# Attention: the coarse weights are added into the fine ones on GpSimd, and the division moves ahead in VectorE's queue

## The chip, the cores and the metric

The kernel runs on one core of one Trainium2 chip. The metric is the device time of one execution in microseconds, taken as the median of several. TensorE (PE, with its weight loads as PEld), VectorE (DVE), ScalarE (ACT), GpSimd (POOL) and SyncE (SP) each work through a queue of their own, in the order of the program, and wait for one another by semaphores.

## The reference

`x` is 2 batches of 1024 tokens of 128 values, fp32. Four layers follow one another, each on the layer norm of `x` and added to `x`: a time-mixing attention, an expert feed-forward layer, a hierarchical attention (the part that is changed), and the same feed-forward layer again. The hierarchical attention has 16 heads of 64 values and blocks of 16 tokens. Level 0 is causal attention inside each block. For levels 1 to 5, q and k are averaged and v is summed over 2, 4, ... 32 tokens, and every second block looks at the block before it:

```python
for lvl, (ql, kl, vl) in enumerate(qkvs):
    ...
    S = S - S.max(-1, keepdims=True)
    A = jnp.exp(S)
    ...
    Ysum = Ysum + jnp.where(keep[None, :, None], y, 0.0)
    Asum = Asum + jnp.where(keep[None, :], Av, 0.0)
out = Ysum / (Asum + EPS)[..., None]
```

`y` are the weighted values of a level and `Av` the sums of its weights; a coarse level's result counts for one fine token in 2, 4, ... 32 (the last of each group). `out` is then projected by `w_out`.

## The kernel before

The changed stage lies between the two feed-forward layers. It works in 16 units (`UNITS`): 2 batches times 8 pairs of heads. A unit has 12 tiles of 128 columns: 8 fine ones (level 0) and 4 rough ones, in which levels 1 to 5 are packed. Its steps, with their lines:

- `project` (L1307, four matmuls of 512 columns), `project_last` (L1314, the packed levels 3 to 5 of q and k) and `values` (L1325, three banks) on TensorE; ScalarE copies each result out of PSUM (`drain`, L1462, L1466, L1467, L1470). These ten or so results and the output go through a ring of two PSUM banks.
- `coarsen` (L1600, L1603) on VectorE makes levels 1 and 2 of q and k.
- `scores` on TensorE (L1340 writes the mask, L1346 adds q times k), FINE and then ROUGH. Both write the same two banks, so the rough scores of a unit wait until VectorE has read the fine ones (`subbed`).
- `soften` on VectorE: maximum (L1563), subtraction (L1564), transpose into `b_e` (L1569). ScalarE takes the exponentials in place (`exponents`, L1477, L1481).
- `weighted` on TensorE: L1362 multiplies the weights with v into Y. L1370 sums the fine weights into Z by a matrix of ones, and L1378 adds the rough ones, 22 matmuls in the code and 44 instructions, to the columns of Z that `places` gives. Y lies in two banks and Z in two others.
- `copy_y` on ScalarE (L1487) takes Y out; `divide` on VectorE transposes Z (L1573), adds epsilon and takes the reciprocal (L1575, L1576) and transposes back (L1578); GpSimd multiplies both (L1656); `project_out` on TensorE (L1388) projects the product in two halves, and `gather_out` on VectorE (L1586) adds each half to `x_tok`.

The order is written out by hand, as a pipeline over units. In pass n, TensorE issues: `project(n+1)` four times, `scores(n, ROUGH)`, `project_last(n+1)`, `values(n+1)`, `weighted(n, FINE)`, `project_out(n-1)`, `weighted(n, ROUGH)`, `scores(n+1, FINE)`. VectorE issues: `soften(n, FINE)`, `divide(n-1)`, `soften(n, ROUGH)`, `gather_out(n-1)`, `coarsen(n+1)`. ScalarE issues: `copy_y(n-1)`, four drains of n+1, the fine exponentials of n, three drains, the rough exponentials, the last drain. GpSimd has the multiplication alone. SyncE loads the weights of unit n two units ahead.

Of the kernel before, what the change touches and what calls it, by code (L numbers as in the profile page):

```python
# [11 lines left out]
ALU = mybir.AluOpType  # L12
# [9 lines left out]
CHUNK = 512  # L22
# [61 lines left out]
def hybrid_block(nc, w, out):  # L84
    with ExitStack() as ctx:
# [1122 lines left out]
        for level in range(1, LEVELS + 1):  # L1208
# [2 lines left out]
            at += 0 if level == 1 else width  # L1211

        h = {n: sem("b_" + n) for n in (
            "shift xn xt x pooled packed packed_odd ready coarse proj drained scored subbed turned expd summed y_out z_out divided normed o "
            "acc").split()}
        w_in, wo_in, bias_in = [sem(f"b_w_in{r}") for r in range(2)], [sem(f"b_wo_in{r}") for r in range(2)], sem("b_bias_in")

        UNITS = BATCH * PAIRS
        IN = 8

        filled = []
        for n in range(-1, UNITS + 1):
# [45 lines left out]
        def places(r, i):  # L1268
            if i < 8:
                return [(slice(0, 64), lambda a: a[:, 64 * i:64 * i + 64])]  # L1270
            if i < 11:
                span, first = (2, 4 * (i - 8)) if i < 10 else (4, 0)
                return [(slice(0, 64), lambda a: a.rearrange("p (g c s) -> p g c s", c=32, s=span)
                         [:, first:first + 4, 16:32, span - 1])]
            found = [(slice(0, 32), lambda a: a.rearrange("p (g c s) -> p g c s", c=32, s=8)[:, :, 16:32, 7]),
                     (slice(32, 48), lambda a: a[:, 256 + 15:512:16])]
            if r == 1:
                found.append((slice(48, 64), lambda a: a[:, 31:512:32]))
            return found

        def last_place(r, i, cols):
            return i == TILES_B - 1 and cols.stop == (48, 64)[r]

        def b_pe(pe):
# [65 lines left out]
            def weighted(n, part):  # L1350
                rough = part == ROUGH
                e = chunk_of(b_e[n % 2], part)
                pe.wait_ge(h["expd"], 2 * n + rough + 1)
                pe.wait_ge(h["drained"], IN * n + (8 if rough else 7))
                if not rough:
                    after(pe, h["y_out"], n)
                for i in range(part.start, part.stop):
                    for head in range(2):
                        for r in range(2):
                            rows, out = slice(64 * r, 64 * r + 64), slice(64 * head, 64 * head + 64)  # L1360
                            for cols, place in places(r, i):
                                pe.matmul(place(Y[r][out]), b_v[n % 2][rows, i, out], e[rows, head, i - part.start, cols],  # L1362
                                          start=(i == 0), stop=last_place(r, i, cols))

                if not rough:
                    after(pe, h["z_out"], n)
                    for head in range(2):
                        for r in range(2):
                            rows, out = slice(64 * r, 64 * r + 64), slice(64 * head, 64 * head + 64)
                            mm = pe.matmul(Z[r][out], b_ones[rows], b_e[n % 2][rows, head * CHUNK:head * CHUNK + CHUNK],  # L1370
                                           start=True, stop=False)
                else:
                    for i in range(part.start, part.stop):
                        for head in range(2):
                            for r in range(2):
                                rows, out = slice(64 * r, 64 * r + 64), slice(64 * head, 64 * head + 64)
                                for cols, place in places(r, i):
                                    mm = pe.matmul(place(Z[r][out]), b_ones[rows], e[rows, head, i - part.start, cols],  # L1378
                                                   start=False, stop=last_place(r, i, cols))
                mm.then_inc(h["summed"], 1)  # L1380

            def project_out(n):
# [24 lines left out]
            for n in range(UNITS + 1):  # L1407
                new, now, old = n + 1 < UNITS, n < UNITS, n >= 1
                if n + 1 == PAIRS:
                    pe.wait_ge(h["x"], STEPS)  # L1410
                    pe.wait_ge(h["packed"], 2)
                    pe.wait_ge(h["packed_odd"], 2)
                if n == 0:
                    pe.wait_ge(h["ready"], 1)
                if new:
                    project(n + 1, 0, 0)
                    project(n + 1, 0, 1)
                    project(n + 1, 1, 0)
                    project(n + 1, 1, 1)
                if now:  # L1420
                    scores(n, ROUGH)
                if new:
                    project_last(n + 1)
                if new:
                    values(n + 1)
                if now:
                    weighted(n, FINE)
                if old:
                    project_out(n - 1)
                if now:  # L1430
                    weighted(n, ROUGH)
                if new:
                    scores(n + 1, FINE)

        def b_act(act):
# [19 lines left out]
            def drain(n, j):  # L1455
                act.wait_ge(h["proj"], IN * n + j + 1)
                src = ring("in", n, j)
                if j < 4:
                    which, part = j // 2, j % 2
                    after(act, h["scored"], 2 * n - 1)  # L1460
                    after(act, h["coarse"], n)
                    act.activation((b_q, b_k)[which][:, part * CHUNK:part * CHUNK + CHUNK], src, ACT.Copy,  # L1462
                                   scale=(D_B ** -0.5, 1.0)[which]).then_inc(h["drained"], 1)
                elif j == 4:
                    after(act, h["scored"], 2 * n)
                    act.activation(b_q[:, QK - P:QK], src[:, 0:P], ACT.Copy, scale=D_B ** -0.5)  # L1466
                    act.activation(b_k[:, QK - P:QK], src[:, P:2 * P], ACT.Copy).then_inc(h["drained"], 1)  # L1467
                else:
                    after(act, h["summed"], 2 * (n - 1) - 1 if j < 7 else 2 * (n - 1))
                    act.activation(b_v[n % 2][:, 4 * (j - 5):4 * (j - 5) + 4, :], src.rearrange("p (i d) -> p i d", d=P),  # L1470
                                   ACT.Copy).then_inc(h["drained"], 1)

# [9 lines left out]
                    i.then_inc(h["expd"], 1)  # L1482

            def copy_y(n):
                act.wait_ge(h["summed"], 2 * n + 2)
                after(act, h["normed"], n)
                act.activation(b_y, psum[:, 4 * 512:6 * 512], ACT.Copy).then_inc(h["y_out"], 1)  # L1487

# [31 lines left out]
        def b_dve(dve, chain):  # L1520
# [35 lines left out]
            def soften(n, part):  # L1556
                rough = part == ROUGH
                count = part.stop - part.start
                s4 = chunk_of(b_s, part)
                top = (b_max[:, 0:16] if part == FINE else b_max[:, 16:24]).rearrange("p (h i) -> p h i", h=2)  # L1560
                src = scores_of[:, :, 0:count, :]
                dve.wait_ge(h["scored"], 2 * n + rough + 1)
                chain(dve.reduce_max(top, src, AX))  # L1563
                dve.tensor_tensor(s4, src, top.unsqueeze(3).to_broadcast([P, 2, count, 64]), ALU.subtract)\  # L1564
                   .then_inc(h["subbed"], 1)
                dve.wait_ge(h["subbed"], 2 * n + rough + 1)
                after(dve, h["summed"], 2 * (n - 2) + rough + 1)
                cols = slice(0, 2 * CHUNK) if part == FINE else slice(2 * CHUNK, QK)
                dve.transpose(b_e[n % 2][:, cols], b_s[:, cols]).then_inc(h["turned"], 1)  # L1569

            def divide(n):
                dve.wait_ge(h["summed"], 2 * n + 2)
                dve.transpose(b_zt, psum[:, 6 * 512:8 * 512]).then_inc(h["z_out"], 1)  # L1573
                dve.wait_ge(h["z_out"], n + 1)
                chain(dve.tensor_scalar(b_rz, b_zt[:, 0:SEQ:32], 1e-8, None, ALU.add))  # L1575
# [45 lines left out]
            pool_first(3)  # L1621
            pool_rest(1)
            for n in range(0, UNITS + 1):
                if n < UNITS:
                    soften(n, FINE)
                if n == 1:
                    dve.wait_ge(h["packed"], BATCH)
                    dve.wait_ge(h["packed_odd"], BATCH)
                if n >= 1:
                    divide(n - 1)  # L1630
                if n < UNITS:
                    soften(n, ROUGH)
                if n == 0:
                    add_bias()
# [4 lines left out]
            dve.wait_ge(h["acc"], 2 * UNITS)  # L1639

        def b_pool_engine(pool):
            for c in range(STEPS):
                norm_power(pool, c + LN_B, b_stats[c][:, 1:2 * CT:2], b_rstd[c])
            pool.memset(b_ones, 1.0).then_inc(h["ready"], 1)
# [5 lines left out]
                i.then_inc(h["packed"], 1)  # L1650
            pool.wait_ge(h["packed_odd"], BATCH)
            for n in range(UNITS):
                pool.wait_ge(h["y_out"], n + 1)
                pool.wait_ge(h["divided"], n + 1)
                after(pool, h["o"], 2 * n)
                pool.tensor_tensor(b_yn, b_y, b_rec, ALU.mult).then_inc(h["normed"], 1)  # L1656

        def b_sp(sp):
            def weights_in(n):
# [182 lines left out]
```

## Time and profile before

| | |
|---|---|
| median of 3 runs | 650.2 us (648.45 to 650.86) |
| the profiled execution | 659.54 us, span 657.7 us, mean granted TensorE clock 0.898 |
| attention, from TensorE's first work in it to the last output added | 271.8 to 538.6 us |
| TensorE in the span | 522.4 us, 79% |
| VectorE, ScalarE, GpSimd | 421.5 (64%), 286.6 (44%), 222.7 us (34%) |

The times of the rows come from the profiled execution, in microseconds from the start of its span. The execution itself took 1.84 us more than its span, and 9.3 us more than the median.

### The profile page before, as it was taken

The numbers are of one execution on the slowest core, as the hardware profiler recorded it, in microseconds if no ns is written. First come the engines' busy times: TensorE is split into PE (matmuls) and PEld (weight loads), VectorE is DVE, ScalarE is ACT, GpSimd is POOL, SyncE is SP. The second block draws the span as 40 slices with busy tenths as digits, with TensorE's granted clock in tenths as the row PEclk, the third lists the DMA queues.
The fourth block names the chain that finished last, engine by engine and source line by source line (L and its number), as shares of the span: only waits on it lengthen the run. The fifth ranks groups of instructions, "written<-read, shape, count | busy, mean of one in ns | idle before, by whom it ended". The sixth has DMA issues, their size and how long they took to land.

```text
span 657.7 us, 17780 instructions
## 1 busy us (share of the span) xinstructions
PE 522.4 (79%) x6948; PEld 316.2 (48%) x6948; DVE 421.5 (64%) x881; ACT 286.6 (44%) x621; POOL 222.7 (34%) x247
## 2 busy tenths in 40 slices
PE   0688785955588995489999999999999736779991
PEld 0232231424353442256777767777777536354440
DVE  1418758794534773667788888888877754636662
ACT  3323332234315882565444444554454115227760
POOL 1317665561272664401111111111211123364651
PEclk9997889866598998599999999999999775899996
DMA  4999500000052893200001000000000000245864
GB/s 137 395 407 116 62 0 1 0 0 1 0 182 65 258 276 103 58 13 15 19 18 27 27 19 18 19 19 18 19 19 6 7 0 1 67 150 162 256 188 144
DMA packets 43601, 54.16 MB, mean 82 GB/s; under 512 B 10816, under 2 KB 34176, under 8 KB 42496
## 3 DMA queue, kind: packets, MB, share of 16 engines
q1 hardware_dynamic: 40960, 47.78, 25.5%
q0 software_dynamic: 2560, 5.26, 2.2%
q8 instruction: 56, 0.92, 0.6%
q14 instruction: 25, 0.20, 0.1%
HBM read 43.55 MB, written 9.48 MB: 81 GB/s over the span
## 4 chain that ended last, share of the span: by engine, by line
PE 61%; DVE 12%; POOL 8%; issue 6%; DMA 6%; ACT 5%; SPq 1%; ACTq 0%; DVEq 0%; POOLq 0%
PE psum L1307 9%; PE psum L1325 7%; PE psum L916 6%; PE psum L1388 5%; PE psum L1362 5%; POOL sorted_x L1137 4%; PE psum L1346 4%; DVE arena L637 2%; PE psum L932 2%; PE psum L263 2%; PE psum L1378 2%; DMA arena<-in_experts 2%; PE psum L1370 2%; PE psum L264 2%; PE psum L923 2%
## 5 line engine op out<-in xcount | busy, mean ns | idle before, releaser
L1656 POOL TENSOR_TENSOR arena<-arena 128x1024 f32<-128x1024 f32 x16 | 37.8, 2363 | 211.0 <-DVE arena L1578 211.0
L1151 POOL DMA_INDIRECT y_tok<-arena,to x48 | 48.4, 1009 | 48.0 <-ACT arena L992 27.7
L1307 PE MATMUL psum<-arena 128*128 128x512 f32 x128 | 63.2, 635 | 1.7 <-ACT arena L1445 1.0
L916 PE MATMUL psum<-experts,arena 128*32 x96 | 51.5, 619 | 3.4 <-DMA arena<-in_experts 2.7
L1462 ACT ACTIVATE arena<-psum 128x512 f32<-128x512 f32 x64 | 38.1, 597 | 36.8 <-PE psum L1307 36.8
L916 PE MATMUL psum<-arena 128*32 128x512 f32 x288 | 52.3, 621 | 0.0
L545 POOL TENSOR_TENSOR arena<-arena 128x512 f32<-128x512 f32 x32 | 37.3, 1180 | 31.8 <-DVE arena L637 31.4
L1586 DVE TENSOR_TENSOR x_tok<-x_tok,psum 128x512 f32<-128x512 f32 x32 | 22.0, 688 | 40.2 <-PE psum L1388 40.2
L1325 PE MATMUL psum<-arena 128*128 128x128 f32 x384 | 46.6, 278 | 1.0 <-ACT arena L1467 1.0
L997 ACT ACTIVATE arena<-experts 128x768 f32 x48 | 40.4, 845 | 15.9 <-issue 15.8
L1325 PEld LDWEIGHTS psum<-arena 128*128 128x128 f32 x384 | 45.1, 192 | 1.2 <-ACT arena L1467 1.2
L1388 PEld LDWEIGHTS psum<-arena 128*128 128x128 f32 x256 | 33.0, 209 | 19.6 <-POOL arena L1656 18.7
L1388 PE MATMUL psum<-arena 128*128 128x128 f32 x256 | 36.2, 300 | 6.4 <-POOL arena L1656 6.4
L631 DVE TENSOR_TENSOR arena<-arena,psum 128x512 f32<-128x512 f32 x32 | 20.1, 682 | 31.7 <-PE psum L278 31.6
L1487 ACT ACTIVATE arena<-psum 128x1024 f32<-128x1024 f32 x16 | 16.4, 1025 | 54.8 <-PE psum L1378 54.8
L637 DVE TENSOR_TENSOR_SCAN arena<-psum,arena 128x512 f32<-128x512 f32 x32 | 39.1, 1263 | 0.0
L1563 DVE TENSOR_REDUCE arena<-psum 128x16 f32<-128x1024 f32 (+1 forms) x32 | 30.7, 958 | 12.7 <-PE psum L1346 12.1
L1137 POOL DMA_INDIRECT sorted_x<-arena,row x32 | 31.1, 972 | 21.7 <-DVE row L1055 12.5
L1362 PE MATMUL psum<-arena 64*64 64x64 f32 (+2 forms) x1728 | 37.1, 226 | 1.2 <-ACT arena L1477 1.2
L1090 DVE COPY arena<-psum 128x256 f32<-128x256 f32 x48 | 20.4, 425 | 27.6 <-PE psum L923 27.3
L1307 PEld LDWEIGHTS psum<-arena 128*128 128x128 f32 x128 | 21.3, 194 | 31.8 <-ACT arena L1462 19.5
L1362 PEld LDWEIGHTS psum<-arena 64*64 64x64 f32 x1728 | 33.4, 139 | 5.6 <-ACT arena L1477 1.4
(198 smaller groups left out, 1176.2 us busy)
## 6 DMA issues: line engine op xcount, KB each, us to landing
arena<-in_experts SPq DMA_DIRECT2D x48, 384.0 KB, 4.8
experts<-in_experts SPq DMA_DIRECT2D x8, 1536.0 KB, 19.0
arena<-sorted_x SPq DMA_DIRECT2D x48, 64.5 KB, 4.0
sorted_x<-zeros SPq DMA_DIRECT2D x2, 1536.0 KB, 21.8
arena<-in_w_qkv SPq DMA_DIRECT2D x16, 192.0 KB, 3.0
arena<-y_tok SPq DMA_DIRECT2D x8, 256.0 KB, 3.7
arena<-in_w_out SPq DMA_DIRECT2D x16, 64.0 KB, 1.9
out<-x_tok SPq DMA_DIRECT2D x4, 256.0 KB, 2.7
```

The lines of the kernel that those rows point to most:

```text
L545: pool.tensor_tensor(a_g[m % HALF], a_r[c % 2], a_state[:, m, 0:CHUNK], ALU.mult).then_inc(s["g"], 1)
L637: dve.tensor_tensor_scan(a_state[:, m, 1:CHUNK + 1], DECAYS[:, :], a_kv[m % HALF], a_state[:, m, 0:1], ALU.mult, ALU.add).then_inc(s["stat ...
L916: mm = pe.matmul(bank[2 + s % 2][rows, :], f_gxt[s % 2][:, rows], weights, start=True, stop=True)
L997: act.activation(f_w_act[s % 5], experts[:, bass.ds(at, WROW)], ACT.Copy).then_inc(t["w_act"], 1)
L1137: pool.indirect_dma_start(out=sorted_x[k], out_offset=bass.IndirectOffsetOnAxis(ap=f_row[:, i:i + 1], axis=0), in_=f_xs[:, i, :], in_offse ...
L1151: pool.indirect_dma_start(out=y_tok, out_offset=bass.IndirectOffsetOnAxis(ap=f_to[:, s:s + 1], axis=0), in_=f_gy[s % 4], in_offset=None).t ...
L1307: pe.matmul(ring("in", n, j)[:, :], b_w[n % 2][:, which * P:which * P + P], x, start=True, stop=True)\
L1325: mm = pe.matmul(ring("in", n, 5 + i // 4)[:, i % 4 * P:i % 4 * P + P], x, b_w[n % 2][:, 2 * P:3 * P], start=True, stop=True)
L1362: pe.matmul(place(Y[r][out]), b_v[n % 2][rows, i, out], e[rows, head, i - part.start, cols], start=(i == 0), stop=last_place(r, i, cols))
L1388: mm = pe.matmul(ring("out", n, i // 4)[:, i % 4 * C:i % 4 * C + C], b_yn[:, i * P:i * P + P], b_wo[n % 2], start=True, stop=True)
L1462: act.activation((b_q, b_k)[which][:, part * CHUNK:part * CHUNK + CHUNK], src, ACT.Copy, scale=(D_B ** -0.5, 1.0)[which]).then_inc(h["drai ...
L1656: pool.tensor_tensor(b_yn, b_y, b_rec, ALU.mult).then_inc(h["normed"], 1)
```

## The change

On GpSimd, `merge(n)` adds the rough weights of a unit into the fine ones, in `b_e` itself: five additions, one for each row of `merged_columns`, of 256, 128, 64, 32 and 32 elements for each partition (the last one on 64 partitions). It waits for the rough exponentials and for the fine weighting, which reads `b_e` as it was. Each addition waits for the one before. TensorE's rough sums are gone; the sum of the fine columns now comes after `weighted(n, ROUGH)`, in `add_weights(n)`, and waits for the five additions. `weighted` signals `weighed` in place of `summed`, and ScalarE's drains and `copy_y` wait for that. On VectorE, `divide(n-1)` now stands ahead of `soften(n, FINE)`; before, it stood behind it.

```diff
+        def merged_columns(a):
+            fine = a[:, 0:2 * CHUNK].rearrange("p (h t) -> p h t", h=2)
+            rough = a[:, 2 * CHUNK:QK].rearrange("p (h i k) -> p h i k", h=2, k=D_B)
+            one = rough[:, :, 0:2].rearrange("p h i (g s) -> p h (i g) s", s=16)
+            two = rough[:, :, 2].rearrange("p h (g s) -> p h g s", s=16)
+            three = rough[:, :, 3, 0:32].rearrange("p h (g s) -> p h g s", s=16)
+            return [(fine.rearrange("p h (g c s) -> p h g c s", c=32, s=2)[:, :, :, 16:32, 1], one),
+                    (fine.rearrange("p h (g c s) -> p h g c s", c=32, s=4)[:, :, :, 16:32, 3], two),
+                    (fine.rearrange("p h (g c s) -> p h g c s", c=32, s=8)[:, :, :, 16:32, 7], three),
+                    (fine[:, :, 256 + 15:512:16], rough[:, :, 3, 32:48]),
+                    (fine[64:128, :, 31:512:32], rough[64:128, :, 3, 48:64])]
...
-                if not rough:
-                    after(pe, h["z_out"], n)
...
-                            mm = pe.matmul(Z[r][out], b_ones[rows], b_e[n % 2][rows, head * CHUNK:head * CHUNK + CHUNK],
-                                           start=True, stop=False)
-                else:
...
-                                for cols, place in places(r, i):
-                                    mm = pe.matmul(place(Z[r][out]), b_ones[rows], e[rows, head, i - part.start, cols],
-                                                   start=False, stop=last_place(r, i, cols))
+                mm.then_inc(h["weighed"], 1)
+
+            def add_weights(n):
+                pe.wait_ge(h["merged"], MERGES * n + MERGES)
+                after(pe, h["z_out"], n)
...
+                        mm = pe.matmul(Z[r][out], b_ones[rows], b_e[n % 2][rows, head * CHUNK:head * CHUNK + CHUNK],
+                                       start=True, stop=True)
                 mm.then_inc(h["summed"], 1)
...
                     weighted(n, ROUGH)
+                    add_weights(n)
                 if new:
                     scores(n + 1, FINE)
...
-                    after(act, h["summed"], 2 * (n - 1) - 1 if j < 7 else 2 * (n - 1))
+                    after(act, h["weighed"], 2 * (n - 1) - 1 if j < 7 else 2 * (n - 1))
...
-                act.wait_ge(h["summed"], 2 * n + 2)
+                act.wait_ge(h["weighed"], 2 * n + 2)
                 after(act, h["normed"], n)
...
-                after(dve, h["summed"], 2 * (n - 2) + rough + 1)
+                after(dve, h["weighed" if rough else "summed"], 2 * (n - 2) + 2 if rough else n - 1)
...
             def divide(n):
-                dve.wait_ge(h["summed"], 2 * n + 2)
+                dve.wait_ge(h["summed"], n + 1)
...
             for n in range(0, UNITS + 1):
-                if n < UNITS:
-                    soften(n, FINE)
...
                 if n >= 1:
                     divide(n - 1)
                 if n < UNITS:
+                    soften(n, FINE)
                     soften(n, ROUGH)
...
+            def merge(n):
+                pool.wait_ge(h["expd"], 2 * n + 2)
+                pool.wait_ge(h["weighed"], 2 * n + 1)
+                for j, (whole, some) in enumerate(merged_columns(b_e[n % 2])):
+                    if j:
+                        pool.wait_ge(h["merged"], MERGES * n + j)
+                    pool.tensor_tensor(whole, whole, some, ALU.add).then_inc(h["merged"], 1)
...
             for n in range(UNITS):
+                if n == 0:
+                    merge(0)
...
                 pool.tensor_tensor(b_yn, b_y, b_rec, ALU.mult).then_inc(h["normed"], 1)
+                if n + 1 < UNITS:
+                    merge(n + 1)
```

## Rows read from the trace of the kernel before

**Rows 1.** The page: busy time by engine, and the chain that ended last by engine.

```profile
PE 522.4 (79%) x6948; PEld 316.2 (48%) x6948; DVE 421.5 (64%) x881; ACT 286.6 (44%) x621; POOL 222.7 (34%) x247
...
PE 61%; DVE 12%; POOL 8%; issue 6%; DMA 6%; ACT 5%; SPq 1%; ACTq 0%; DVEq 0%; POOLq 0%
```

**Rows 2.** Busy time by window: window, length, PE, PEld, DVE, ACT, POOL, clock, DMA.

```profile
406.93:421.94 15.01, 15.01 (x316) 11.00 (x320) 12.20 (x21) 7.24 (x15) 2.37 (x1) 1.00 0.06 15
```

**Rows 3.** The chain of waits through one unit: start, length, what.

```profile
408.02 3.73 PE psum L1307 x8
411.75 0.22 PE psum L1340 x2
...
412.58 0.64 PE psum L1314 x4
413.23 2.74 PE psum L1325 x24
415.97 1.09 PE psum L1362 x64
417.06 0.86 PE psum L1370 x8
417.92 1.98 PE psum L1388 x16
419.90 0.83 PE psum L1362 x38
...
420.79 0.82 PE psum L1378 x36
```

**Rows 4.** The timeline of VectorE in the same unit.

```profile
408.09 1.23 DVE L1563 TENSOR_REDUCE arena<-psum 128x16 f32<-128x1024 f32 x1 [0.35 <-PE psum L1346]
409.35 1.22 DVE L1564 TENSOR_TENSOR arena<-psum,arena 128x1024 f32<-128x1024 f32 x1
...
411.77 1.21 DVE L1573 STREAM_TRANSPOSE arena<-psum 128x1024 f32<-128x1024 f32 x1
...
413.63 1.25 DVE L1578 STREAM_TRANSPOSE arena<-arena 128x1024 f32<-128x1024 f32 x1
...
419.94 0.69 DVE L1586 TENSOR_TENSOR x_tok<-x_tok,psum 128x512 f32<-128x512 f32 x1 [0.20 <-PE psum L1388]
...
422.33 0.42 DVE L1603 TENSOR_REDUCE arena<-arena 128x64 f32<-128x256 f32 x1
```

**Rows 5.** The timeline of ScalarE in the same unit.

```profile
412.28 1.05 ACT L1477 ACTIVATE arena<-arena 128x1024 f32<-128x1024 f32 x1
...
413.44 0.27 ACT L1467 ACTIVATE arena<-psum 128x128 f32<-128x128 f32 x1
```

**Rows 6.** Groups of GpSimd's instructions by line and shape, whole span.

```profile
L1656 POOL TENSOR_TENSOR arena<-arena 128x1024 f32<-128x1024 f32 x16 | 37.8, 2363 | 211.0 <-DVE arena L1578 211.0
...
L553 POOL TENSOR_TENSOR arena<-arena 128x128 f32<-128x128 f32 x1 | 0.4, 448 | 4.2 <-ACT arena L465 4.2
...
L1649 POOL COPY arena<-arena 128x16 f32<-128x16 f32 x2 | 0.4, 192 | 0.0
```

**Rows 7.** The timeline at the end of the stage, where the projections have run out.

```profile
514.41 1.23 DVE L1564 TENSOR_TENSOR arena<-psum,arena 128x1024 f32<-128x1024 f32 x1
...
515.78 0.41 PE L1340 MATMUL psum<-attend_bf 64*128 64x256 bf16 x2 [2.70 <-DVE arena L1564]
...
522.47 3.78 PE L1388 MATMUL psum<-arena 128*128 128x128 f32 x16 [0.71 <-POOL arena L1656]
```

**Rows 8.** Busy time by window, around two idle stretches of TensorE in the first stage.

```profile
71.40:73.30 1.90, 0.04 (x5) 0.07 (x4) 1.90 (x4) 0.60 (x1) 0.00 (x0) 1.00 0.48 57
73.30:76.80 3.50, 3.50 (x13) 1.44 (x14) 3.50 (x5) 1.27 (x2) 2.41 (x3) 0.51 0.29 3
100.40:102.30 1.90, 0.08 (x4) 0.11 (x4) 1.90 (x4) 0.60 (x1) 0.00 (x0) 1.00 0.00 0
102.30:105.70 3.40, 2.21 (x14) 0.92 (x15) 3.40 (x5) 1.27 (x2) 2.35 (x3) 1.00 0.00 0
```

More of the change, by code:

```diff
@@ L1213, in hybrid_block @@
         h = {n: sem("b_" + n) for n in (
-            "shift xn xt x pooled packed packed_odd ready coarse proj drained scored subbed turned expd summed y_out z_out divided normed o "
+            "shift xn xt x pooled packed packed_odd ready coarse proj drained scored subbed turned expd weighed merged summed y_out z_out divided normed o "
             "acc").split()}
@@ L1219, in hybrid_block @@
         IN = 8
+        MERGES = LEVELS
         filled = []
@@ L1361, in weighted @@
                             for cols, place in places(r, i):
-                                pe.matmul(place(Y[r][out]), b_v[n % 2][rows, i, out], e[rows, head, i - part.start, cols],
-                                          start=(i == 0), stop=last_place(r, i, cols))
-                if not rough:
-                    after(pe, h["z_out"], n)
-                    for head in range(2):
-                        for r in range(2):
-                            rows, out = slice(64 * r, 64 * r + 64), slice(64 * head, 64 * head + 64)
-                            mm = pe.matmul(Z[r][out], b_ones[rows], b_e[n % 2][rows, head * CHUNK:head * CHUNK + CHUNK],
-                                           start=True, stop=False)
-                else:
[L1373 to L1376, printed above, removed]
-                                for cols, place in places(r, i):
-                                    mm = pe.matmul(place(Z[r][out]), b_ones[rows], e[rows, head, i - part.start, cols],
-                                                   start=False, stop=last_place(r, i, cols))
+                                mm = pe.matmul(place(Y[r][out]), b_v[n % 2][rows, i, out], e[rows, head, i - part.start, cols],
+                                               start=(i == 0), stop=last_place(r, i, cols))
+                mm.then_inc(h["weighed"], 1)
+            def add_weights(n):
+                pe.wait_ge(h["merged"], MERGES * n + MERGES)
+                after(pe, h["z_out"], n)
+                for head in range(2):
+                    for r in range(2):
+                        rows, out = slice(64 * r, 64 * r + 64), slice(64 * head, 64 * head + 64)
+                        mm = pe.matmul(Z[r][out], b_ones[rows], b_e[n % 2][rows, head * CHUNK:head * CHUNK + CHUNK],
+                                       start=True, stop=True)
                 mm.then_inc(h["summed"], 1)
```

## The prediction, made before the changed kernel ran

> **What bounds the kernel now.** I began with the page: TensorE is busy for 79% of the span and carries 61% of the chain that ended last, VectorE 12% [rows 1]. An average over stages says little here, so I cut the attention's steady stretch by unit. In a whole unit TensorE is busy for 15.01 of 15.01 us at granted clock 1.00; VectorE has 12.20, ScalarE 7.24 and GpSimd 2.37 us of work [rows 2]. The chain of waits inside one unit is TensorE alone, piece after piece [rows 3]. So time comes off this stage only by taking work off TensorE, and only until another engine's queue takes over the unit.
>
> The next thing to look at is how far the other queues are behind. VectorE's one is close. In [rows 4] it adds the second half of the projected output (from 419.94), coarsens the next q and k until 422.75, and then stands still for only 0.35 us before it starts on the fine scores (that is the 0.35 in the row at 408.09, one unit earlier). Its free time lies elsewhere, in front of the two additions of the output. What the change does with that 0.35 us is the whole question.
>
> **What it removes.** The rough sums: 44 small matmuls of L1378 per unit. With the 44 rough weightings, with which they are mixed, they take from 419.90 to 421.61, 1.71 us [rows 3]; half of it, 0.86 us, goes. Over 16 units this is 13.7 us, if TensorE stays the bound. The sum over the fine weights, 0.86 us (417.06 to 417.92), remains but comes after the rough weighting and waits for GpSimd.
>
> **What it adds on GpSimd.** Five additions per unit, 256, 128, 64, 32 and 32 elements wide, each waiting for the one before. No row shows a strided two-input addition there. The nearest are 128x128 at 448 ns and 128x1024 at 2363 ns [rows 6], a line of about 0.17 us and 2.14 ns an element; five of them are 5 x 0.17 + 512 x 2.14 ns = 1.95 us, and with 0.1 us for each wait about 2.5 us. Below, five of the smallest operations there, 0.19 us each [rows 6], give 1.0 us; above, with strided elements at twice the price, 3.5 us, with the fixed part doubled as well 4.4 us. I take 2.5, from the row nearest in size. They can start when the fine weighting is through and TensorE then still has the output projection (1.98 us) and the rough weighting (0.86 us) ahead of the new sum, so 2.84 us are hidden. Above that TensorE waits, though this reaches the unit's length only once the sum ends later than VectorE is free for it: by the leg below, VectorE is through 0.04 + 2.81 us after the output projection, 4.83 us after the fine weighting, of which the sum needs 0.86 and the signals some 0.3, so the merge may take some 3.7 us. Each microsecond beyond is one per unit. GpSimd's own queue has room: its multiplication follows the division, which now comes early, and ends before the merge can start.
>
> **What it moves.** Now divide(n-1) stands ahead of soften(n, FINE) in VectorE's queue: transpose of the sums, addition, reciprocal, transpose, from 411.77 to 414.88, 3.11 us [rows 4]. Before, this lay behind the subtraction of the fine scores, beside TensorE's values. The subtraction is what the rough scores on TensorE wait for, since both lie in the same two PSUM banks, and everything behind them (the projection of the coarse tail, the values, both weightings, the output projection) stands in TensorE's queue. The leg on VectorE, from the end of the output projection to the rough scores, is:
> - 0.04 us to the second addition of the output, and 2.81 us for this and the coarsening, 419.94 to 422.75 [rows 4];
> - 3.11 us of division, new in this place;
> - 2.48 us of maximum and subtraction, 408.09 to 410.57 [rows 4];
> - 0.03 us at two seams (as between 409.32 and 409.35), and 0.14 us from the subtraction to TensorE, 515.64 to 515.78 [rows 7].
> Together 8.64 us. TensorE has for this stretch, after the change, 0.85 us of rough weighting, 0.86 us of sum, 1.42 us of fine scores (421.61 to 423.03, one unit after 408.02) and 3.73 us of projections: 6.86 us [rows 3]. So it stands still for 1.78 us in front of the rough scores. The rest of the loop is TensorE's: 0.83 + 0.65 + 2.74 + 1.09 + 1.98 = 7.29 us, 411.75 to 417.06 and the output projection [rows 3]. One wait more comes in there: ScalarE does the fine exponentials ahead of the drain of the coarse tail, 412.28 to 413.71 [rows 5], and the second bank of values wants that drain. Counted from the subtraction, transpose, exponential and drain end at 0.03 + 1.25 + 0.1 + 1.43 = 2.8 us, and TensorE comes there at 0.14 + 0.83 + 0.65 + 0.91 = 2.5 us: 0.3 us.
>
> The loop is 8.64 + 7.29 + 0.3 = 16.23 us against 15.01: **1.22 us more per unit**, with 0.86 us less work on TensorE. It closes in the 13 intervals between the outputs of units 0 and 13: 13 x 1.22 = 16 us. First unit and end, where no projections fill TensorE, I take at nothing: at the end the division is serial before and after, and the merge of the last unit (2.5 us) is partly paid by the 0.86 us and by an output projection that no longer waits for GpSimd; 2 us either way.
>
> **The clock.** A standing TensorE can lose its clock. In [rows 8] it is idle from 71.40 to 73.30, 1.9 us, and the next 3.5 us run at 0.51; from 100.40 to 102.30 it is idle just as long, and the next 3.4 us stay at 1.00. The stall of 1.78 us falls between these outcomes, and behind it lie 7.3 us of TensorE's work that is on the loop. At the lower level, 1.2 GHz, the output projection takes 3.78 us [rows 7] in place of 1.98, so a stretch of 3.5 us there costs some 1.7 us. I take one fall in every two units, as one of the two rows has it: 6 or 7 x 1.7 = 11 us. Ends: none, 0; every one of 13, 22 us. The Trainium skill ("TensorE: Matmul & The Clock Gate", HAM oscillation) asks only for idle gaps longer than this one to be avoided; by it the clock would hold and the sum would be 16 us. The row at 71.40 differs from that.
>
> **Sum.** 16 + 11 = 27 us. All durations are of one execution of 659.5 us (span 657.7), 9.3 us above the median of 650.2; the unit that I read runs at clock 1.00 throughout, so that the surplus is hardly in this stage, and I add the difference to the median: **677 us**.
>
> **Rivals.**
> - The same loop, but the clock holds in all units: 650.2 + 16 = 666 us. For it speaks the row at 100.40. Chance 0.26.
> - The clock falls in nearly every unit, or the merge takes over 3.7 us: 650.2 + 16 + 22 = 688 us for the first; for the second, at 4.4 us, 13 x 0.7 = 9 us more than the forecast, 686 us. Against the first speaks the row at 100.40, against the second the 448 ns. Together 0.17.
> - **Faster**: TensorE stays the bound, and the 0.86 us come off each unit: 650.2 - 13.7 = 636.5 us. The place is VectorE's leg between the output projection and the rough scores; it decides at 6.86 us. It would have to be 1.78 us shorter than my 8.64, for example if GpSimd's multiplication slows VectorE in the rows of before and no longer does. Against it: the same operations at the end of the stage, beside other company, have the same durations (1.23 us for the subtraction, [rows 7]), and the 3.11 us of division run before GpSimd starts. For it: VectorE has only 12.20 us of work in a unit. Chance 0.08.
> - No change: the leg at 7.7 us, so that stall and saving cancel, 650 us. The diff leaves no other way to this, as matmuls and order do change. Chance 0.03.
>
> **How the numbers follow.** Forecast (the loop, falls in a part of the units) 0.46, with its own range 670 to 684. 664 takes in the clock that holds, less 2 us for the ends; 692 takes in a fall in every unit, with 4 us for a merge at its upper bound. Left out are the two cases at or under 650 (0.11) and what lies above 692 (0.05). About 0.5% is what a measurement of this kernel can tell from no change. Faster by more 0.08, within it 0.03, slower 0.89.
>
> **What would show it.** Right: unit periods near 16.2 us or more; TensorE idle by about 1.8 us in front of the rough scores, released by VectorE's subtraction; VectorE without a pause from the second addition of the output to the fine subtraction, and idle instead ahead of the additions; five merges in 2 to 3 us and no long wait ahead of the sums; granted clock below 1.00 in some units. Wrong: a period near 14.2 us with TensorE busy throughout (the leg is shorter); a wait ahead of the sums that GpSimd releases (the merge is longer); clock 1.00 throughout (then 666).

## The result and the profile after

The changed kernel is slower: 671.35 us median (666.49 to 675.06), against 655.48 us for the kernel before in the same comparison; ratio 1.0282, 95% interval 1.0229 to 1.0335. The ratio is that of the means without the executions that lie over 1.5% above the fastest of their kernel (658.80 and 659.39 us of the kernel before), and so not the quotient of the two medians. On the median of 650.2 us that the prediction started from, it makes +18.3 us, 668.5 us. 677 was forecast, in a range of 664 to 692.

The page after, busy time by engine, and the chain that ended last:

```profile
PE 509.2 (76%) x6244; PEld 304.5 (46%) x6244; DVE 420.9 (63%) x881; ACT 284.6 (43%) x621; POOL 256.7 (38%) x327
...
PE 38%; DVE 30%; issue 10%; POOL 9%; ACT 7%; DMA 5%; SPq 1%; ACTq 0%; POOLq 0%; DVEq 0%
```

Against [rows 1], TensorE lost 13 us of work and 23 points of the chain, and VectorE went from 12% to 30% of the chain with the same work. Part of the chain has moved from TensorE to VectorE.

A unit by window (columns as in [rows 2]):

```profile
403.11:419.39 16.28, 14.62 (x269) 10.34 (x269) 12.11 (x21) 7.12 (x15) 4.50 (x6) 1.00 0.07 18
```

16.28 us instead of 15.01. TensorE is busy for 14.62 of it; the clock stays at 1.00. The chain of waits through one unit, from the end of one output projection to the end of the next (L1594 adds the output, L1608 and L1611 coarsen, L1581 to L1586 divide, L1571 and L1572 are maximum and subtraction, L1577 transposes, L1338 are the values, L1375 the weighting, L1395 the output projection):

```profile
408.27 0.04 DVE x_tok L1594
...
408.87 0.28 DVE arena L1608
...
411.07 1.17 DVE arena L1581
...
412.87 1.26 DVE arena L1586
414.15 1.24 DVE arena L1571
...
415.41 1.23 DVE arena L1572
...
416.67 1.25 DVE arena L1577
...
418.91 0.26 ACT arena L1474
419.17 0.18 ACT arena L1475
...
419.39 2.05 PE psum L1338 x16
421.44 1.09 PE psum L1375 x64
422.53 2.00 PE psum L1395 x16
...
424.55 0.04 DVE x_tok L1594
```

In [rows 3] this chain was TensorE from end to end. Now it leaves TensorE with the output projection, goes through VectorE's queue in its order (output, coarsening, division, fine softening), and comes back over ScalarE's drain, L1474 and L1475, to the second bank of values. The projections, the fine scores, the rough weighting and the sum are no longer in it. The timeline of the next unit shows the waits themselves:

```profile
422.71 2.48 POOL L1655 TENSOR_TENSOR arena<-arena 128x256 f32<-128x256 f32 x5 [6.12 <-PE psum L1375]
423.66 0.69 DVE L1594 TENSOR_TENSOR x_tok<-x_tok,psum 128x512 f32<-128x512 f32 x1 [3.70 <-PE psum L1395]
...
425.24 0.65 PE L1385 MATMUL psum<-arena 64*64 64x512 f32 x3
...
427.77 3.80 PE L1320 MATMUL psum<-arena 128*128 128x512 f32 x8
...
433.06 0.29 PE L1353 MATMUL psum<-attend_bf 64*128 64x256 bf16 x2 [1.50 <-DVE arena L1572]
...
435.67 2.05 PE L1338 MATMUL psum<-arena 128*128 128x128 f32 x16 [0.16 <-ACT arena L1475]
```

The reader is to see three things. TensorE stands still for 1.50 us ahead of the rough scores, and VectorE's subtraction (L1572) releases it. VectorE stands idle too, for 3.70 us, but ahead of the output's additions, where it shortens nothing. And the merge (L1655) takes 2.48 us and ends at 425.19, just as TensorE comes to the sums (L1385) at 425.24: it costs no wait.

The starts of VectorE's fine subtraction (L1564, after it L1572) account for the stage. From the first of the 16 to the last output added it took 252.5 us before and 270.1 us after, +17.6: the first interval 17.56 and 20.32 us (+2.8), the other 14 together 210.8 and 228.2 us (+17.5), the end 24.15 and 21.56 us (-2.6). The spans of the two profiled executions differ by 10.0 us only, as the other stages, which the change leaves as they are, took some 7.6 us less in the second one.

### The profile page after: what moved, and what is told of

It is laid out like the page before. It is cut to its first block, busy times and chain, and to the rows that moved or that the text cites. A ratio compares the mean times of both kernels' runs of the same rounds, so it can differ in the third digit from the quotient of the medians.

```text
span 667.7 us, 16483 instructions
## 1 busy us (share of the span) xinstructions
PE 509.2 (76%) x6244; PEld 304.5 (46%) x6244; DVE 420.9 (63%) x881; ACT 284.6 (43%) x621; POOL 256.7 (38%) x327
## 4 chain that ended last, share of the span: by engine, by line
PE 38%; DVE 30%; issue 10%; POOL 9%; ACT 7%; DMA 5%; SPq 1%; ACTq 0%; POOLq 0%; DVEq 0%
PE psum L1395 5%; PE psum L1338 5%; PE psum L916 5%; POOL sorted_x L1137 4%; PE psum L1375 3%; DVE arena L1586 3%; DVE arena L1611 3%; DVE arena L1581 3%; DVE arena L1577 3%; DVE arena L1571 3%; DVE arena L1572 3%; DVE arena L637 2%; POOL y_tok L1151 2%; DVE arena L1608 2%; PE psum L263 2%
## 5 line engine op out<-in xcount | busy, mean ns | idle before, releaser
L1655 POOL TENSOR_TENSOR arena<-arena 128x256 f32<-128x256 f32 (+4 forms) x80 | 34.6, 433 | 108.2 <-PE psum L1375 98.4
L1594 DVE TENSOR_TENSOR x_tok<-x_tok,psum 128x512 f32<-128x512 f32 x32 | 22.0, 688 | 63.6 <-PE psum L1395 63.6
L1338 PE MATMUL psum<-arena 128*128 128x128 f32 x384 | 49.3, 279 | 3.1 <-ACT arena L1475 3.1
L1338 PEld LDWEIGHTS psum<-arena 128*128 128x128 f32 x384 | 45.3, 192 | 5.8 <-ACT arena L1475 5.8
L1395 PE MATMUL psum<-arena 128*128 128x128 f32 x256 | 36.3, 300 | 5.7 <-POOL arena L1673 5.7
L1375 PE MATMUL psum<-arena 64*64 64x64 f32 (+2 forms) x1728 | 36.5, 224 | 0.8 <-ACT arena L1485 0.8
L1395 PEld LDWEIGHTS psum<-arena 128*128 128x128 f32 x256 | 33.0, 209 | 7.6 <-POOL arena L1673 6.6
L1375 PEld LDWEIGHTS psum<-arena 64*64 64x64 f32 x1728 | 32.9, 138 | 4.7 <-ACT arena L1485 1.0
## 6 DMA issues: line engine op xcount, KB each, us to landing
experts<-in_experts SPq DMA_DIRECT2D x8, 1536.0 KB, 18.3
```

Source lines behind the costliest of these rows:

```text
L1338: mm = pe.matmul(ring("in", n, 5 + i // 4)[:, i % 4 * P:i % 4 * P + P], x, b_w[n % 2][:, 2 * P:3 * P], start=True, stop=True)
L1375: mm = pe.matmul(place(Y[r][out]), b_v[n % 2][rows, i, out], e[rows, head, i - part.start, cols], start=(i == 0), stop=last_place(r, i, cols))
L1395: mm = pe.matmul(ring("out", n, i // 4)[:, i % 4 * C:i % 4 * C + C], b_yn[:, i * P:i * P + P], b_wo[n % 2], start=True, stop=True)
```

## The experiments

The theory: VectorE's queue is the loop, because the division stands in it between the output of one unit and the fine subtraction of the next. The first rival: the merge on GpSimd, on which the sums wait, holds TensorE up. The interval between fine subtractions, in a steady stretch of the profile, is the measure ("unit" below); it repeats to a few hundredths of a microsecond in most of a run, far better than a total.

**The division behind the softening again** (the order of VectorE as before, the merge kept):

```diff
             for n in range(0, UNITS + 1):
+                if n < UNITS:
+                    soften(n, FINE)
...
                     divide(n - 1)
                 if n < UNITS:
-                    soften(n, FINE)
                     soften(n, ROUGH)
```

> The changed kernel with divide(n-1) put back behind soften(n, FINE); the merge on GpSimd and the sum after it stay. Theory (VectorE's order makes the loop): the 3.1 us of division leave the leg, the unit goes from 16.28 to about 15.0 us, the wait ahead of the rough scores is gone, and a short one (0.4 to 0.6 us) comes ahead of the output projection, which GpSimd's multiplication releases, as TensorE now reaches it 0.86 us earlier; total 646 to 652 us, within 1% of the kernel before. Rival (the merge holds TensorE up): the unit stays at 16.2 to 16.3 us, the total at 668 to 675.

The unit is 15.00 us. The wait ahead of the rough scores is gone, and the one that was expected instead is there:

```profile
423.63 2.19 PE L1395 MATMUL psum<-arena 128*128 128x128 f32 x16 [0.37 <-POOL arena L1674]
```

So the move alone costs 1.28 us a unit, and without it the merge brings nothing: TensorE waits again, here. The total was 654.95 us, 1.0076 of the kernel before (1.0033 to 1.012), within the 1% but above the 652: the first interval, 19.70 us, is still 2.1 us longer than before, with a wait of 1.87 us for the first unit's merge and, behind it, a fall of the granted clock (0.50 from 291.5 to 294.5).

**The division moved, without the merge** (the kernel before, with only VectorE's order changed):

```diff
             for n in range(0, UNITS + 1):
-                if n < UNITS:
-                    soften(n, FINE)
...
                     divide(n - 1)
                 if n < UNITS:
+                    soften(n, FINE)
                     soften(n, ROUGH)
```

> The kernel before with divide(n-1) ahead of soften(n, FINE), and nothing else of the change. Theory: the same leg of VectorE, and TensorE with the fine sum still on the loop, so 16.28 + 0.86 = 17.1 us a unit, TensorE idle by 1.6 to 1.9 us ahead of the rough scores; total some 27 us above the kernel before. Rival (the merge holds TensorE up, the order of VectorE costs nothing): 15.0 us a unit, as in the kernel before.

The unit is 17.14 us, as worked out: without GpSimd's part the wait is there all the same, 1.70 us long. The total, 684.22 us in a single run, is 33 us above the median of 650.95, where some 27 were expected. One of the 14 steady units is 18.35 us, and this one shows the clock. Windows of the unit that lost it, and of the next, each with the wait and then a stretch behind it:

```profile
419.70:421.35 1.65, 0.00 (x0) 0.00 (x0) 1.58 (x3) 0.60 (x1) 1.50 (x1) 1.00 0.00 0
423.30:426.70 3.40, 3.40 (x19) 3.40 (x18) 1.24 (x2) 1.76 (x6) 0.00 (x0) 0.53 0.00 0
438.00:439.70 1.70, 0.04 (x1) 0.00 (x0) 1.63 (x3) 0.60 (x1) 1.55 (x1) 1.00 0.01 5
440.00:443.40 3.40, 3.24 (x55) 2.98 (x54) 2.85 (x4) 1.91 (x4) 0.00 (x0) 1.00 0.00 0
```

The same wait of 1.70 us, the same work behind it, and the clock falls to half once and not the next time.

**The coarsening ahead of the output's additions**, in VectorE's 3.70 us of idle time:

```diff
-                if n >= 1:
-                    gather_out(n - 1)
                 if n + 1 < UNITS:
                     coarsen(n + 1)
+                if n >= 1:
+                    gather_out(n - 1)
```

> The changed kernel with coarsen(n+1) ahead of gather_out(n-1) in VectorE's queue, so that the coarsening fills the idle time ahead of the output's additions. Theory: 2.2 us leave the leg; the division is then held by the sums themselves, and from their end VectorE needs 3.1 + 2.5 us against TensorE's 5.2 us of fine scores and projections, so the unit comes to 15.2 to 15.6 us with 0.5 to 0.8 us of wait ahead of the rough scores; total 653 to 660 us. Rival (the merge): it stays at 16.2 to 16.3 us.

15.48 us a unit, and 663.98 us in total, above the expected 660. The coarsening, which the change doesn't touch, returns 0.8 us when it leaves the leg. The wait ahead of the rough scores is down to 0.70 us; the division now starts when the sums are done:

```profile
426.62 1.25 DVE L1581 STREAM_TRANSPOSE arena<-psum 128x1024 f32<-128x1024 f32 x1 [1.23 <-PE psum L1385]
```

**One addition of 32 elements in place of five** (the sums lack the other coarse weights):

```diff
-        MERGES = LEVELS
+        MERGES = 1
...
-                for j, (whole, some) in enumerate(merged_columns(b_e[n % 2])):
+                for j, (whole, some) in enumerate(merged_columns(b_e[n % 2])[3:4]):
```

> The changed kernel with one addition of 32 elements in place of the five (the sums lack the other coarse weights). Theory: the merge is covered, the unit stays at 16.2 to 16.3 us. Rival (the merge holds TensorE up): over 2 us leave GpSimd, the unit falls to 15 us or below.

16.28 us a unit, to the hundredth that of the full merge: the rival falls. The total was 667.58 us in a single run. Only the first interval got shorter, 18.23 us, so the 2.8 us at the start are mostly the merge of the first unit, which nothing covers. In the changed kernel that is the wait ahead of its sums:

```profile
295.47 1.09 PE L1385 MATMUL psum<-arena 64*64 64x512 f32 x8 [1.89 <-POOL arena L1655]
```

**Every addition twice** (the coarse weights count twice in the sums):

```diff
-        MERGES = LEVELS
+        MERGES = 2 * LEVELS
...
-                for j, (whole, some) in enumerate(merged_columns(b_e[n % 2])):
+                for j, (whole, some) in enumerate(2 * merged_columns(b_e[n % 2])):
```

> The changed kernel with every addition of the merge made twice, the coarse weights thus counted twice in the sums: 5.0 us in place of 2.5. Theory: the first 0.8 us of it are free, as VectorE comes to the sums only at 4.6 us after the merge's start and the sum takes 1.2 us after its end; the other 1.7 us lengthen the loop: 17.8 to 18.1 us a unit, total 692 to 700 us. Rival (the merge is covered whatever its length, as VectorE is the bound): 16.3 us.

18.01 us a unit where the clock held, and 19.16 to 19.32 us in 6 of the 14; the total of 702.57 us lies above what was expected, by these six. Now the merge takes 5.07 us, and TensorE waits for it, not for VectorE:

```profile
402.88 5.07 POOL L1655 TENSOR_TENSOR arena<-arena 128x256 f32<-128x256 f32 x10 [6.10 <-PE psum L1375]
...
408.00 1.09 PE L1385 MATMUL psum<-arena 64*64 64x512 f32 x8 [2.31 <-POOL arena L1655]
```

Of 5.07 us, 18.01 - 16.28 = 1.73 us come out in the unit. If each microsecond beyond what is free is one per unit, as forecast, 3.3 us are free (3.7 were forecast). Only one length beyond the free part was run, so that this slope isn't shown by itself.

**A longer wait**, two or five more small operations in the division:

```diff
                 chain(dve.tensor_scalar(b_rz, b_zt[:, 0:SEQ:32], 1e-8, None, ALU.add))
+                for _ in range(2):
+                    chain(dve.tensor_scalar(b_rz, b_rz, 1.0, None, ALU.mult))
                 chain(dve.reciprocal(b_rz, b_rz))
```

> The changed kernel with two more small VectorE operations (a multiplication by one, about 0.21 us each) in the division, so that TensorE's wait ahead of the rough scores grows from 1.50 to about 1.9 us. Theory: the leg is the loop, 16.28 + 0.43 = 16.7 us a unit, and the granted clock now falls in some units, each of them longer by 1.2 us or more; total 675 to 690 us. Rival (VectorE is not on the loop): 16.28 us.

> The same with five of them: the wait grows to about 2.6 us. Theory: 17.3 to 17.4 us a unit where the clock holds, and it falls in half of the units or more, each longer by 1.2 to 1.7 us, mean 18 us or more; total 695 to 712 us. Rival (the clock has nothing to do with the length of the wait): no unit off 17.35 us.

What was added to the division came out in the unit one for one, 16.72 and 17.36 us where the clock held (684.11 and 696.75 us in total; with five, the mean is 17.9 us, just under what was expected). In these kernels, each with one such wait in a unit and one profiled execution, more units lose the clock the longer the wait is:

| kernel | wait of TensorE | steady units with a fall | a unit without and with it |
|---|---|---|---|
| the changed one | 1.50 us | 0 of 14 | 16.28 |
| division moved alone | 1.70 us | 1 of 14 | 17.14, 18.35 |
| two more operations | 1.94 us | 5 of 14 | 16.72, 17.9 |
| merge twice | 2.31 us, ahead of the sums | 6 of 14 | 18.01, 19.2 |
| five more operations | 2.6 us | 7 of 14 | 17.36, 18.5 |

**Where the rough sums' gain went.** With the division back, 0.86 us should have come off; the unit had 15.00 us. So the multiplication was cut into two halves, and each half of the output projection waits for its own half only, that the first may start earlier:

```diff
-                pool.tensor_tensor(b_yn, b_y, b_rec, ALU.mult).then_inc(h["normed"], 1)
+                for j in range(2):
+                    half = slice(j * CHUNK, j * CHUNK + CHUNK)
+                    pool.tensor_tensor(b_yn[:, half], b_y[:, half], b_rec[:, half], ALU.mult).then_inc(h["normed"], 1)
```

> The division behind the fine softening again, as in the run before, and GpSimd's multiplication in two halves of 512 columns, so that the first half of the output projection waits for half of it alone. Theory: the wait of 0.4 us ahead of the output projection goes, TensorE is the bound with its 14.6 us, so the unit is 14.5 to 14.7 us instead of 15.0; with the first unit, which is about 2 us longer with the merge than without, the total is 0.2 to 1% below the kernel before. Rival (something else on TensorE took the place of the rough sums): the unit stays at 15.0 us and the total 0.5 to 1% above it.

15.00 us again, ratio 1.0019 (0.9967 to 1.0071): not what was expected. The wait has only moved on, to the second half of the projection, which needs the PSUM bank of the last values; ScalarE drains it behind the rough exponentials:

```profile
435.06 1.13 PE L1395 MATMUL psum<-arena 128*128 128x128 f32 x8 [0.39 <-ACT arena L1478]
```

Next, that drain ahead of these exponentials:

```diff
-                    for j in range(4, 7):
+                    for j in range(4, 8):
                         drain(n + 1, j)
...
-                if new:
-                    drain(n + 1, 7)
```

> The kernel with the multiplication in halves, and ScalarE's drain of the third bank of values ahead of the rough exponentials instead of behind them. The second half of the output projection, which waited 0.39 us for that bank, then starts at once. Theory (the merge is next in line): the merge still ends about 2.5 us after the rough exponentials, and TensorE now comes to the sums 0.3 to 0.4 us before that, so the unit stays at 14.9 to 15.0 us with the wait moved to the sums, released by GpSimd; total within 0.5% of the kernel before. Rival (the drain was the last wait): 14.6 us a unit, total 0.5 to 1% below it.

15.16 us a unit, a little worse than expected, ratio 1.0124 (1.004 to 1.0209), and the wait has moved to the sums, as the theory had it:

```profile
432.54 1.09 PE L1385 MATMUL psum<-arena 64*64 64x512 f32 x8 [0.64 <-POOL arena L1654]
```

The same with the short merge (one addition, the sums lack the other coarse weights):

> The same with one addition of 32 elements in place of the five (the sums lack the other coarse weights). Theory: with the merge out of the way TensorE has no wait left, 14.5 to 14.7 us a unit. Rival (TensorE's own work did not get shorter by taking the rough sums off it): 14.9 to 15.0 us.

14.34 us a unit, a little below the range (639.33 us in total, a single run), and no wait of TensorE left:

```profile
400.00:414.34 14.34, 14.34 (x270) 10.28 (x269) 12.20 (x21) 7.35 (x14) 2.78 (x3) 1.00 0.07 21
```

This is what the rough sums are worth to TensorE: 15.01 - 14.34 = 0.67 us a unit. To have it with the whole merge, the sums were put behind work that covers it:

```diff
                     weighted(n, ROUGH)
-                    add_weights(n)
                 if new:
                     scores(n + 1, FINE)
+                if now:
+                    add_weights(n)
```

> The kernel with the division behind the fine softening, the multiplication in halves and the drain ahead of the rough exponentials, and the sums of a unit issued on TensorE behind the next unit's fine scores, which take 1.4 us, instead of ahead of them. Theory: the 0.6 us that TensorE waited for the merge are covered by these scores, VectorE needs the sums only after it has softened them, and nothing is left to wait for: 14.3 to 14.4 us a unit, total 1 to 1.6% below the kernel before (some 639 to 643 where that has 649). Rival (the merge itself slows the others beside it): 14.6 us or more, total above 645.

638.79 us against 651.94, ratio 0.9793 (0.9745 to 0.9841): faster than both kernels. Most units are 14.2 to 14.35 us (the first steady one 15.05), with TensorE busy all of the one shown:

```profile
414.35:428.70 14.35, 14.35 (x270) 10.29 (x268) 12.19 (x21) 7.34 (x15) 4.67 (x7) 1.00 0.08 22
```

```profile
422.37 2.47 POOL L1655 TENSOR_TENSOR arena<-arena 128x256 f32<-128x256 f32 x5 [0.48 <-ACT arena L1490]
...
426.22 1.04 PE L1385 MATMUL psum<-arena 64*64 64x512 f32 x8
```

The merge takes its 2.47 us here too, to 424.84, and the sums come 1.4 us later without a wait. The first interval is 16.02 us, so that the start is covered as well.

## Why the prediction came out as it did

**The loop: right.** VectorE's leg was put at 8.64 us; from the end of the output projection, 424.44, to the rough scores at 433.06 it took 8.62. The rest of the loop, with the wait for the drain, was put at 7.59 and took 16.28 - 8.62 = 7.66. The unit was put at 16.23 and is 16.28. The wait ahead of the rough scores was put at 1.78 us and is 1.50, as TensorE's own work beside the leg takes 7.12 us and not 6.86: most of the difference is the rough weighting and the sum, which need 1.91 us from 424.44 to 426.35, where 1.71 were reckoned.

**The count and the ends: nearly.** The loop held in 14 intervals, not 13, and made 17.5 us, not 16. The ends were taken at nothing, 2 us either way; they are +2.8 us (mostly the first unit's merge, which in the short form leaves 0.7) and -2.6 us. There, from the start of the last fine subtraction to the output projection of the unit before, it was 8.06 us (514.41 to 522.47 in [rows 7]) and is 5.57 (529.39 to 534.96). Between the two stood the fine sum, 1.93 us at half clock, which now comes later, and the wait of 0.71 us for GpSimd's multiplication, which the early division has removed.

**The merge: right.** 2.5 us forecast, 2.48 measured, no wait. It was all but used up, though: the sums come 0.05 us after it.

**The clock: wrong.** This is the step that failed. One fall in every two units at 1.7 us each, 11 us of the 27, was read from [rows 8]; there was none in the 14 steady units of the profiled execution. The term was worth nothing, and it is what put 677 us too high. Two errors add up. The wait was 0.28 us shorter than worked out, and in the table one fall in 14 units comes with 1.70 us and five with 1.94 (that the falls begin between 1.50 and 1.70 us rests on that single one). And two idle stretches of the first stage say little of how often a given wait lets the clock fall. What decides whether one wait or the next does so stays open. The price was too high as well: a fall made a unit 1.2 us longer, not 1.7. With the division moved alone, the slow stretch comes upon the values, where it takes the place of the wait for the drain: where the clock holds, the values there take 3.20 us to the start of the weighting behind them (405.63 to 408.83), against 2.84 us before (413.06 to 415.90), so that 0.36 of the 0.5 us are accounted for.

Outside these waits the changed kernel does lose its clock: at the end of the stage, as the kernel before does [rows 7], and in the first interval, behind the wait of 1.89 us for the first merge:

```profile
296.60:299.90 3.30, 3.30 (x67) 2.29 (x66) 3.04 (x4) 0.00 (x0) 0.00 (x0) 0.50 0.03 5
```

The fall in the first interval cost nothing that shows: with two more operations the clock held there behind a wait of 1.88 us (1.00 over the first interval), and the interval is longer by the same 0.43 us as a unit is by 0.44 (20.75 against 20.32). The Trainium skill ("TensorE: Matmul & The Clock Gate", HAM oscillation), by which a gap of 1.50 us leaves the clock alone, agrees with the 14 steady units of the changed kernel. It does not agree with the fall behind 1.89 us above, nor with the longer waits: with 2.6 us, still below the gaps of which that section warns, half of the units lost it, and the measurement decides.

The case of the loop with the clock held, put at 666 us and a chance of 0.26, is what came. The measured 668.5 us lie below the forecast's own 670 to 684; they are inside 664 to 692 because that range took this case in.

**The faster rival** needed a leg of 6.86 us. The leg can be made that short, as the experiments show, but not by what the change does: the division must leave it. Nor does that decide it: with the division back the wait ahead of the rough scores was gone, and the unit stayed at 15.00 us, held by waits for GpSimd and ScalarE that this rival did not name; and the 0.86 us were worth 0.67.

## What to carry to other kernels

A queue with 12.2 of 15.0 us of work looks free and is not: what counts is where in its order the free time lies, and this one had 0.35 us at the place where 3.1 us were put in, and another 1.0 us before TensorE came to need the result (410.57 to 411.75 in [rows 3] and [rows 4], less 0.14 us of signal). Write the chain from one engine's last signal through the other's queue to the next wait, and compare it with the work that the waiting engine has in the meantime; here that gave the unit to 0.05 us. When work is taken off the engine that bounds the kernel, follow the next wait, and the one after it: three of them took the gain in turn here, and only moving the consumer of the new result behind work that it doesn't need brought it out.

## What the runs showed of the hardware

Idle stretches of one and the same length let TensorE's granted clock fall or not: 1.70 us did so in 1 of 14 units, 1.94 us in 5, 2.6 us in 7, in one execution each. Where the division was moved alone, the unit behind the one with the fall had the same wait and the same work and kept its clock. The granted clock was 0.53, close to the lower of its two levels (1.2 and 2.4 GHz), over the 3.40 us of the row at 423.30, and 1.00 again from 426.50 to 430.00.

The strided in-place additions on GpSimd took a little longer than the one plain addition in the rows, though by less than I allowed for:

```profile
L1655 POOL TENSOR_TENSOR arena<-arena 128x256 f32<-128x256 f32 x16 | 11.8, 739 | 103.2 <-PE psum L1375 98.4 <-ACT arena L1489 4.8
...
L1655 POOL TENSOR_TENSOR arena<-arena 128x128 f32<-128x128 f32 x16 | 8.4, 526 | 1.3
```

526 ns for 128x128, the mean of 16, against 448 for a single one in [rows 6]. Forty-four matmuls that took 0.86 us by their share of a mixed run were worth 0.67 us when they went.
